# The offsets' convolution on four column quarters, reordered table copies and index steps, and one early gather of zero rows

## The chip, the cores and the metric

The kernel runs on all 8 cores of one Trainium2 chip, and each core computes half the rows of one of four images. The metric is device microseconds of the slowest core. The cores exchange nothing: each reads all four images, because a mean and a variance are taken over the whole batch.

## The reference

Two layers follow each other. The first is a non-local block with a residual; the second is a deformable 3x3 convolution.

```python
# layer 0, x is (4, 128, 48, 48), Ci = 64
g_x, phi_x = maxpool2x2(conv1x1(x, Wg, bg)), maxpool2x2(conv1x1(x, Wp, bp))   # 576 keys
theta_x = conv1x1(x, Wt, bt)                                                  # 2304 queries
a = softmax(einsum('bcn,bcm->bnm', theta_x, phi_x))
y = einsum('bnm,bcm->bcn', a, g_x)
x = batchnorm_train(conv1x1(y, Ww, bw), gamma, beta) + x     # statistics of all four images
# layer 1
om = conv3x3(x, w_off, b_off)                       # 27 channels: 18 offsets, 9 masks
py, px = grid + tap + offset                        # 9 sampling points for each pixel
cols = bilinear_gather(x, py, px) * sigmoid(mask)   # 4 neighbours of each point
out = relu(batchnorm(einsum('bckhw,ock->bohw', cols, w) + b))
```

## The kernel before

**Attention.** The core goes through 72 tiles of 128 queries. TensorE (PE) makes scores and transposes, ScalarE (ACT) the exponentials and the rounded upper part of each weight, VectorE (DVE) maxima, reciprocals and the lower part, GpSimd (POOL) multiplies by the reciprocal (`normalize`, line 1292). All of it is written out by hand, and each engine runs its instructions in the order of its block.

**From attention to the gathers.** When the batch statistics are known, the core's own rows plus one more on either side lie in `xp` (128 channels, padded rows of 49). They are scaled and shifted by ACT (`affine`, line 879) and get the residual from DVE (`residual`, line 1144) in row pieces; POOL does the last piece (lines 1326 and 1328). While this starts, PE runs five 128x512 matmuls that nobody reads (`stay_warm`, line 625).

From `xp` the core builds a table in HBM, `patch_table`: each row holds a pixel's 128 channels and those of the pixel one row below, so that one read of two adjoining rows (2 KB) gives all four neighbours of a sampling point. The 19 tiles of the table are made in six groups of 2, 3, 4, 4, 3 and 3. For each group PE transposes two columns sets (`table_group`, line 642), ACT copies one and DVE the other from PSUM to `stage` (lines 886 and 1151), and SyncE (SP) stores the group as soon as both are copied (line 408). A tile of the table is 128 KB, so the groups are 256, 384, 512, 512, 384 and 384 KB. A group waits for the copies of the group two before it, because PSUM holds two.

**The offsets.** `offset_conv` (line 645) is the 3x3 convolution with 27 output channels, nine taps of K=128 in fp32, for five pieces of the core's 24 rows (`PIECES`: 3, 3, 2, 8 and 8 rows). ACT copies a piece to `om_sb` with the bias (`copy_offsets`, line 893). `turn_offsets` (line 679) turns it by a matmul with the identity, so that pixels come to lie on partitions. DVE computes from it the row numbers of the table (`index`, line 1180) and the corner weights (`weights`, line 1206); ACT the masks (`mask`, line 900). The first piece is done in thirds between table groups 2 to 5.

**The gathers.** POOL waits until all six groups are stored (`tab_stored`) and the first row numbers are there (`idx_ready`), then issues 81 indirect DMAs (line 1341): nine chunks of 128 pixels by nine taps, each 128 rows of 2 KB, into three `patch` buffers. Their completion (`landed`) releases DVE's corner products (line 1245) and sums (lines 1253 and 1258) for groups of taps, ACT's products of one tap (line 912), PE's transposes (line 692) and the output convolution (line 701).

Of the kernel before, what the change touches and what calls it, by code (L numbers as in the profile page):

```python
# [32 lines left out]
U32 = mybir.dt.uint32  # L33
ALU = mybir.AluOpType
ACT = mybir.ActivationFunctionType
# [8 lines left out]
UN = ROWS * W  # L44
# [15 lines left out]
MK = FULL + 1  # L60
KK = 9
PW = W + 1
XP = (H + 2) * PW + CH
# [43 lines left out]
def deformable_nonlocal(nc, x, w_0, w_off, w_conv, base_in, out):  # L107
    ctx = ExitStack()
    with ctx:
        def sb(name, shape, dt=F32, scope=ctx):  # L110
            return scope.enter_context(nc.sbuf_tensor(name, shape, dt))

        def sem(name):
            return ctx.enter_context(nc.semaphore(name))
# [6 lines left out]
            (W0_PG, C), (W0_T, C), (W0_W, C), (W0_I, C), (W0_PAR, PARS)))  # L121
        wo = sb("wo", [C, KK, 3 * KK])
        wd = sb("wd", [C, KK, C])
# [5 lines left out]
        merged = sb("merged", [C, 3 + 6])  # L129
        mv = sb("mv", [C, 2])  # L130
        var2 = sb("var2", [C, 2])
        sd2 = sb("sd2", [C, 2])
# [39 lines left out]
        idx = sb("idx", [CH, TAPS], U32)  # L172
        om_sb = sb("om_sb", [3 * KK, OWN * UN])
        msk = sb("msk", [CH, CHUNKS, KK])
# [34 lines left out]
        pad_zeroed = sem("pad_zeroed")  # L209
        gaps_stored = sem("gaps_stored")  # L210
        pg_done = sem("pg_done")
        pooled = sem("pooled")
# [34 lines left out]
        tab_copied = [sem("tab_copied_act"), sem("tab_copied_dve")]  # L247
        tab_stored = [sem(f"tab_stored{g}") for g in range(NGRP)]
        conv_done = sem("conv_done")
        om_ready = sem("om_ready")  # L250
# [21 lines left out]
        def side(cols, bank=SIDE_BANK):  # L272

            return ps[:, bank, 0:cols]
# [100 lines left out]
        def _(sp):  # L375
# [20 lines left out]
            for b in range(2, B):  # L396
                load_x(b)
            sp.dma_start(wo[:, :, :], w_off).then_inc(w1_loaded, 16)
            sp.dma_start(wd[:, :, :], w_conv).then_inc(w1_loaded, 16)
# [17 lines left out]
        def _(pe):  # L417
# [203 lines left out]

            def stay_warm(count):

                for _ in range(count):
                    pe.matmul(side(4 * C), ident, x_own[:, 0:4 * C], start=True, stop=True)  # L625

            stay_warm(5)

# [15 lines left out]

            def offset_conv(i, part=0, parts=1):


                q0, q1 = PIECES[i]
                n = (q1 - q0) * W
                mms = []  # L650
                for k in (4, 3, 5, 0, 1, 2, 6, 7, 8):
                    dy, dx = divmod(k, 3)
                    lo, hi = q0 + dy, q1 + dy
                    if lo == 0:
                        mms += [(k, W, n, tap_rows(lo + 1, hi, dx)), (k, 0, W, halo[:, 0, dx:dx + W])]
                    elif hi == OWN_ROWS + 2:
                        mms += [(k, 0, n - W, tap_rows(lo, hi - 1, dx)), (k, n - W, n, halo[:, 1, dx:dx + W])]
                    else:
                        mms += [(k, 0, n, tap_rows(lo, hi, dx))]
# [3 lines left out]
                for j in range(len(mms) * part // parts, len(mms) * (part + 1) // parts):  # L663
                    k, lo, hi, rhs = mms[j]
                    mm = pe.matmul(ps[0:3 * KK, OM_BANK[i], lo:hi], wo[:, k, :], rhs,
                                   start=(j == 0), stop=(j == len(mms) - 1))
                if part == parts - 1:
                    mm.then_inc(conv_done, 1)

            def turn_offsets(i):  # L670

                c0, c1 = SETS[i]
                pe.wait_ge(om_ready, PIECE_OF_SET[i])
                for below in range(2):
                    for g in range(2):
                        if tab_bank(g, below) == OMT_BANK[i]:
                            pe.wait_ge(tab_copied[below], NGRP)
                for c in range(c0, c1):
                    tr = pe.matmul(ps[:, OMT_BANK[i], (c - c0) * 3 * KK:(c - c0 + 1) * 3 * KK],
                                   om_sb[:, c * CH:(c + 1) * CH], ident[0:3 * KK, 0:3 * KK], start=True, stop=True)  # L680
                tr.then_inc(omt_done, 1)
# [26 lines left out]

            beside = range(2, 5)
            for g in range(NGRP):  # L710
                table_group(g)
                if g in beside:
                    if g == beside[0]:
                        pe.wait_ge(halo_ready, 1)
                    offset_conv(0, beside.index(g), len(beside))
            turn_offsets(0)
            offset_conv(1)
            offset_conv(2)
# [33 lines left out]
        def _(act):  # L752
# [136 lines left out]
            def copy_offsets(i):  # L889

                q0, q1 = PIECES[i]
                act.wait_ge(conv_done, i + 1)
                act.activation(om_sb[:, q0 * W:q1 * W], ps[0:3 * KK, OM_BANK[i], 0:(q1 - q0) * W], ACT.Identity,
                               bias=par[0:3 * KK, P_BOFF:P_BOFF + 1]).then_inc(om_ready, 1)

# [67 lines left out]
        def _(dve):  # L963
# [297 lines left out]
            dve.wait_ge(w1_loaded, 16 * 3)  # L1261
            for i in range(2):
                index(i)
                weights(i)

# [18 lines left out]
        def _(pool):  # L1284
            pool.memset(zeros[:, :], 0.0).then_inc(pad_zeroed, 1)
            pool.memset(merged[:, 0:1], float((UNITS - 1) * UN)).then_inc(count_set, 1)
            pool.memset(xp[:, :], 0.0).then_inc(pad_zeroed, 1)

            def normalize(n):
# [114 lines left out]
```

## Time and profile before

| | |
|---|---|
| median of 3 runs | 350.11 us (344.61 to 351.08) |
| the profiled execution | 342.88 us |
| its span on the slowest core (core 6) | 341.1 us (other cores 338.7 to 340.6) |
| POOL, share of the chain that ended last | 26%, PE 47% |
| span until the attention's last matmul | about 193 us |
| the 81 gathers on core 6 | from 208.8 us to 331.9 us |

The span is the time from a core's first to its last instruction. The chain that ended last is the path of work followed back from the last instruction, each step to what released it. A row of the timeline gives the start, the duration, the engine, the line of the kernel, the operation, output and input, and in square brackets the idle time before it and what ended it. fp32 matmuls appear as two records for one instruction of the kernel. SPq and POOLq are the parts of an engine that issue DMAs and take waits.

### The profile page before, as it was taken

Reading aid. Unit: us, or ns where it says so; the run is one execution under the profiler, and the core shown is the slowest. Engines: PE = TensorE matmul, PEld = TensorE weight load, DVE = VectorE, ACT = ScalarE, POOL = GpSimd, SP = SyncE. Lnnn points to the kernel's source line nnn. Section 1 sums busy time; section 2 is a strip of 40 time slices with the busy share of each in tenths; the row PEclk is TensorE's granted clock in tenths of the full one; section 3 lists DMA queues with packets and bytes.
Section 4 is the critical chain, followed back from the end, with each engine's and each line's share of the span. In section 5 each row is a group of like instructions: output and inputs, shape, how many; then the busy total and the mean of one; then the engine's idle time right before and its main releaser. Section 6 shows DMA issues by size and latency. Waiting matters only on the chain.

```text
span 341.1 us, 4910 instructions; the slowest of 8 cores (338.7 to 341.1 us)
## 1 busy us (share of the span) xinstructions
PE 262.8 (77%) x1507; PEld 213.0 (62%) x1507; DVE 272.2 (80%) x582; ACT 189.1 (55%) x474; POOL 180.5 (53%) x185
## 2 busy tenths in 40 slices
PE   2999999999999999999999998951122751319575
PEld 1467988999888998889999786340111330104354
DVE  0589999899999999999999677779995585757664
ACT  1377799877897768878888471020222242232253
POOL 5236257432375332224344024787788887878870
PEclk9999999999999999999999999965555767556979
DMA  7365010000100001000000054656555566565561
GB/s 197 117 202 168 4 35 2 3 0 4 35 0 2 0 3 24 13 0 2 1 3 0 0 200 155 188 161 187 161 167 160 173 168 201 158 197 171 162 198 55
DMA packets 10113, 31.34 MB, mean 92 GB/s; under 512 B 1719, under 2 KB 2664, under 8 KB 10088
## 3 DMA queue, kind: packets, MB, share of 16 engines
q0 software_dynamic: 6480, 21.24, 21.8%
q1 hardware_dynamic: 3608, 9.80, 9.5%
q8 instruction: 12, 0.20, 0.2%
q14 instruction: 13, 0.11, 0.1%
HBM read 27.02 MB, written 3.13 MB: 88 GB/s over the span
## 4 chain that ended last, share of the span: by engine, by line
PE 47%; POOL 26%; issue 10%; DVE 8%; DMA 4%; ACT 3%; POOLq 1%; SPq 0%; DVEq 0%; ACTq 0%
POOL patch L1341 26%; PE ps L577 15%; PE ps L509 10%; PE ps L501 9%; DVE e_lo L1060 2%; DMA x_own<-in_x 2%; PE ps L440 2%; PE ps L427 2%; DVE nmax L1042 2%; PE ps L481 1%; PE ps L642 1%; PE ps L442 1%; PE ps L441 1%; PE ps L625 1%; DMA patch<-patch_table,idx 1%
## 5 line engine op out<-in xcount | busy, mean ns | idle before, releaser
L1341 POOL DMA_INDIRECT patch<-patch_table,idx x81 | 98.7, 1219 | 34.1 <-issue 24.4
L1292 POOL TENSOR_SCALAR a_sb<-e_sb,rden 128x640 f32<-128x640 f32 x72 | 57.9, 804 | 90.8 <-DVE rden L1050 90.7
L825 ACT ACTIVATE e_hi<-ps 128x256 fp32r<-128x256 f32 (+1 forms) x144 | 59.8, 438 | 23.5 <-PE ps L509 20.5
L1060 DVE TENSOR_TENSOR e_lo<-ps,e_hi 128x256 fp32r<-128x256 f32 (+1 forms) x144 | 65.4, 482 | 5.5 <-ACT e_hi L825 3.8
L509 PE MATMUL ps<-w,a_sb 128*128 128x128 f32 x360 | 66.8, 274 | 0.5 <-DVE e_lo L1060 0.4
L692 PE MATMUL ps<-w,samp 128*128 128x128 f32 x81 | 21.6, 392 | 57.1 <-DVE samp L1258 56.8
L1245 DVE TENSOR_TENSOR patch<-patch,wts 128x512 f32<-128x512 f32 (+2 forms) x29 | 39.2, 1351 | 25.4 <-DMA patch<-patch_table,idx 25.4
L912 ACT ACTIVATE patch<-patch,wts 128x128 f32<-128x128 f32 x64 | 20.4, 389 | 62.6 <-DMA patch<-patch_table,idx 62.6
L692 PEld LDWEIGHTS ps<-w,samp 128*128 128x128 f32 x81 | 13.2, 194 | 67.0 <-DVE samp L1258 66.1
L1042 DVE TENSOR_REDUCE nmax<-ps 128x1 f32<-128x576 f32 x72 | 53.9, 749 | 0.9 <-PE ps L501 0.4
L813 ACT ACTIVATE e_sb<-ps,nmax 128x576 f32<-128x576 f32 x72 | 53.2, 739 | 2.5 <-DVE nmax L1042 2.4
L501 PE MATMUL ps<-phi,theta 128*128 128x288 f32 x288 | 53.1, 306 | 0.3 <-DVE theta L990 0.2
L509 PEld LDWEIGHTS ps<-w,a_sb 128*128 128x128 f32 x360 | 45.8, 140 | 6.1 <-issue 3.2
L577 PE MATMUL ps<-e_hi,gw_hi 128*128 128x384 f32 x120 | 44.7, 372 | 0.7 <-DVE stats L1069 0.6
L501 PEld LDWEIGHTS ps<-phi,theta 128*128 128x128 f32 x288 | 42.9, 188 | 2.5 <-DVE theta L990 0.8
L701 PE MATMUL ps<-cols,wd 128*128 128x128 f32 (+1 forms) x90 | 29.8, 477 | 8.7 <-ACT cols L923 8.6
L577 PE MATMUL ps<-e_hi,gw_lo 128*128 128x384 f32 x96 | 34.3, 357 | 0.0
L577 PE MATMUL ps<-e_lo,gw_hi 128*128 128x384 f32 x120 | 30.4, 353 | 0.0
L1253 DVE TENSOR_TENSOR sides<-patch 128x1024 f32<-128x1024 f32 (+2 forms) x29 | 26.2, 903 | 5.1 <-ACT patch L912 2.7
L701 PEld LDWEIGHTS ps<-cols,wd 128*128 128x128 f32 x90 | 17.8, 253 | 15.9 <-ACT cols L923 7.4
L1298 POOL TENSOR_TENSOR x_lo<-x_rest,x_hi 128x384 fp32r<-128x384 f32 x18 | 18.0, 1004 | 15.3 <-ACT x_hi L795 14.9
L577 PEld LDWEIGHTS ps<-e_hi,gw_hi 128*128 128x128 f32 x120 | 22.6, 188 | 2.7 <-issue 1.0
(112 smaller groups left out, 374.2 us busy)
## 6 DMA issues: line engine op xcount, KB each, us to landing
x_rest<-in_x SPq DMA_DIRECT2D x6, 576.0 KB, 8.7
patch<-patch_table,idx POOLq DMA_INDIRECT x81, 3.8
patch_table<-stage SPq DMA_DIRECT2D x3, 384.0 KB, 2.5
patch_table<-stage SPq DMA_DIRECT2D x2, 512.0 KB, 3.1
phi<-phi SPq DMA_DIRECT2D x3, 288.0 KB, 3.0
x_own<-in_x SPq DMA_DIRECT2D x1, 576.0 KB, 8.0
wd<-in_w_conv SPq DMA_DIRECT2D x1, 576.0 KB, 10.0
x_own<-in_x SPq DMA_DIRECT2D x1, 384.0 KB, 6.1
```

The source lines that it names most:

```text
L501: return pe.matmul(ps[:, F_BANK[n % 2] + h, 0:MH], theta[:, u, c * CH:(c + 1) * CH], phi[:, u // UPI, part, h * MH:(h + 1) * MH], start=(p ...
L509: return pe.transpose(ps[:, turned_bank(n, part), col:col + CH], a_sb[:, n % 4, at:at + CH], ident)
L577: mm = pe.matmul(attended(u)[:, c0 * CH:c1 * CH], w[:, u // UPI, k, :], e[:, u % 2, k, c0 * CH:c1 * CH], start=(i == 0), stop=(i == len(TE ...
L692: tr = pe.transpose(ps[:, col_bank(n, i), (k - k0) * CH:(k - k0 + 1) * CH], samp[:, n % NCH, k, :], ident)
L701: mm = pe.matmul(ps[:, bank, span], wd[:, k, :], cols[:, u % 2, k, span], start=(k == 0), stop=(k == KK - 1))
L813: act.activation(e_sb[:, n % 4, :].rearrange("p (h m) -> p h m", h=2), ps[:, F_BANK[n % 2]:F_BANK[n % 2] + 2, 0:MH], ACT.Exp, bias=nmax[:, ...
L825: act.activation(e_hi[:, u % 2, k0:k1, span], ps[:, turned_bank(n, part), 0:(k1 - k0) * CH].rearrange("p (k n) -> p k n", n=CH), ACT.Copy) ...
L1042: dve.tensor_reduce(nmax[:, n % 4:n % 4 + 1], ps[:, F_BANK[n % 2]:F_BANK[n % 2] + 2, 0:MH], AX.XY, ALU.max, negate=True).then_inc(nmax_rea ...
L1060: dve.tensor_tensor(e_lo[:, u % 2, k0:k1, span], ps[:, turned_bank(n, part), 0:(k1 - k0) * CH].rearrange("p (k n) -> p k n", n=CH), e_hi[: ...
L1245: dve.tensor_tensor(products, products, wts[:, t0:t0 + 4 * taps].unsqueeze(2).to_broadcast([CH, 4 * taps, C]), ALU.mult)\
L1292: pool.tensor_scalar(a_sb[:, n % 4, :].rearrange("p (h m) -> p h m", h=2), with_twin(e_sb[:, n % 4, :]), rden[:, n % 4:n % 4 + 1], 0.0, AL ...
L1341: pool.indirect_dma_start(patch[:, n % NCH, k].rearrange("p j o -> p (j o)"), None, patches, bass.IndirectOffsetOnAxis(ap=idx[:, n * KK + ...
```

## The change

`offset_conv` no longer writes all its taps to the same 27 partitions of PSUM. The weights are padded with zeros to 32 columns, and the matmuls of a piece go in turn to partitions 0 to 31, 32 to 63, 64 to 95 and 96 to 127, so that each quarter gathers a fourth of the taps. The sum of the four quarters is made by `turn_offsets`, whose identity is replaced by a matrix of four stacked identities (`fold`). `om_sb` grows to 128 partitions. Taps that need a masked edge row come last.

The first piece is no longer cut in thirds: it stands whole after table group 0, and its `turn_offsets` between groups 2 and 3. ACT copies it before the copy of group 2 and loads its sigmoid table after the last copy instead of before group 3's. DVE runs `index(0)` ahead of the second halo mask. The last of the five unread matmuls is half as wide. POOL zeroes the padding and builds `fold` in the attention's 37th tile. Before it waits for the table, POOL issues one indirect DMA of 128 times row 0 (a row of zeros, stored at the start of the program) into the first patch buffer and waits for it.

```diff
-        wo = sb("wo", [C, KK, 3 * KK])
+        wo_padded = sb("wo_padded", [C, KK, QUARTER])      # QUARTER = 32
+        fold = sb("fold", [C, 3 * KK])
...
-            sp.dma_start(wo[:, :, :], w_off).then_inc(w1_loaded, 16)
+            sp.dma_start(wo_padded[:, :, 0:3 * KK], w_off).then_inc(w1_loaded, 16)
...
-            stay_warm(5)
+            stay_warm(4 * C, 4 * C, 4 * C, 4 * C, 2 * C)
...
+                for j, (k, lo, hi, rhs) in enumerate(mms):
+                    p0 = j % 4 * QUARTER
+                    mm = pe.matmul(ps[p0:p0 + QUARTER, OM_BANK[i], lo:hi], wo_padded[:, k, :], rhs,
+                                   start=(j < 4), stop=(j >= len(mms) - 4))
+                    if j >= len(mms) - 4:
+                        mm.then_inc(conv_done, 1)
...
-                                   om_sb[:, c * CH:(c + 1) * CH], ident[0:3 * KK, 0:3 * KK], start=True, stop=True)
+                                   om_sb[:, c * CH:(c + 1) * CH], fold[:, :], start=True, stop=True)
...
-            beside = range(2, 5)
-            for g in range(NGRP):
+            pe.wait_ge(padded, 4)
+            table_group(0)
+            pe.wait_ge(halo_ready, 1)
+            offset_conv(0)
+            for g in range(1, 3):
                 table_group(g)
-                if g in beside:
-                    if g == beside[0]:
-                        pe.wait_ge(halo_ready, 1)
-                    offset_conv(0, beside.index(g), len(beside))
             turn_offsets(0)
+            for g in range(3, NGRP):
+                table_group(g)
             offset_conv(1)
...
                 affine(g)
+                if g == NGRP - 2:
+                    copy_offsets(0)
                 if g >= 2:
                     copy_table(g - 2)
-            preload(ACT.Sigmoid, 2)
             for g in range(NGRP - 3, NGRP):
                 copy_table(g)
-            copy_offsets(0)
+            preload(ACT.Sigmoid, 2)
             mask(0)
...
-            dve.wait_ge(x1_ready, NGRP - 1)
-            mask_halo(OWN_ROWS + 1, 1, P_BOT)
...
+            index(0)
+            dve.wait_ge(x1_ready, NGRP - 1)
+            mask_halo(OWN_ROWS + 1, 1, P_BOT)
+            weights(0)
+            index(1)
+            weights(1)
...
+            def pad_offset_weights():
+
+                pool.memset(wo_padded[:, :, 3 * KK:], 0.0).then_inc(padded, 1)
+                pool.tensor_tensor(fold[:, :], ident[:, 0:3 * KK], ident[:, QUARTER:QUARTER + 3 * KK], ALU.add)                    .then_inc(padded, 1)
+                for q in range(2, 4):
+                    pool.wait_ge(padded, q)
+                    pool.tensor_tensor(fold[:, :], fold[:, :], ident[:, q * QUARTER:q * QUARTER + 3 * KK], ALU.add)                        .then_inc(padded, 1)
...
                 normalize(n)
+                if n == TILES // 2:
+                    pad_offset_weights()
...
             pool.wait_ge(gaps_stored, 16)
+            pool.wait_ge(index_zeroed, 1)
+            pool.indirect_dma_start(patch[:, 0, 0].rearrange("p j o -> p (j o)"), None,
+                                    table[0:PW, :].rearrange("r (e i) -> (r e) i", i=1),
+                                    bass.IndirectOffsetOnAxis(ap=no_index[:, 0:1], axis=0)).then_inc(path_open, 16)
+            pool.wait_ge(path_open, 16)
             for g in range(NGRP):
                 pool.wait_ge(tab_stored[g], 16)
```

On PE, just behind the unread matmuls, these rows stood before. `ps<-w,xp` is a transpose for the table, `wo` marks the offsets' convolution; `x1_ready` is the residual's semaphore, `tab_copied` that of the table copies.

```order
L642 MATMUL ps<-w,xp 128x128 [waits x1_ready,w1_loaded]
L642 MATMUL ps<-w,xp 128x128 x3
L642 MATMUL ps<-w,xp 128x128 [waits x1_ready]
L642 MATMUL ps<-w,xp 128x128 x5
L642 MATMUL ps<-w,xp 128x128 [waits tab_copied_act,x1_ready]
L642 MATMUL ps<-w,xp 128x128 x3
L642 MATMUL ps<-w,xp 128x128 [waits tab_copied_dve]
L642 MATMUL ps<-w,xp 128x128 x3
L665 MATMUL ps<-xp,wo 27x144 [waits halo_ready]
L665 MATMUL ps<-xp,wo 27x144 x2
L665 MATMUL ps<-xp,wo 27x96
```

In the changed kernel the same place of PE reads so, from the first transpose of group 0 to the turn of the first offsets (`fold`); the six split taps and group 1 are left out.

```order
L648 MATMUL ps<-w,xp 128x128 [waits x1_ready,padded,w1_loaded]
L648 MATMUL ps<-w,xp 128x128 x3
L673 MATMUL ps<-xp,wo_padded 32x144 [waits halo_ready]
L673 MATMUL ps<-xp,wo_padded 32x144 x5
...
L648 MATMUL ps<-w,xp 128x128 [waits tab_copied_act,x1_ready]
L648 MATMUL ps<-w,xp 128x128 x3
L648 MATMUL ps<-w,xp 128x128 [waits tab_copied_dve]
L648 MATMUL ps<-w,xp 128x128 x3
L687 MATMUL ps<-fold,om_sb 128x27 [waits om_ready]
L648 MATMUL ps<-w,xp 128x128 [waits tab_copied_act,x1_ready]
```

The convolution moved ahead of groups 1 and 2, and the turn, which stood behind group 5, now stands ahead of group 3 and waits there for ACT's copy.

On POOL, between the last residual piece (L1350) and the first gathers (L1368), the changed kernel has one more DMA.

```order
L1350 TENSOR_TENSOR xp<-xp,x_own 128x6x48 [waits last_affine]
L1357 DMA patch<-patch_table,no_index 128x512 [waits index_zeroed,gaps_stored]
L1368 DMA patch<-patch_table,idx 128x512 [waits tab_stored3,tab_stored4,tab_stored2,tab_stored5,tab_stored1,idx_ready,tab_stored0,path_open]
L1368 DMA patch<-patch_table,idx 128x512 x3
L1368 DMA patch<-patch_table,idx 128x512 [waits idx_ready]
```

The waits for the table moved behind the new DMA, and a wait for that DMA itself joined them.

## Rows read from the trace of the kernel before

**Rows 1.** The page's costliest groups: the gathers, busy us and mean ns, idle before.

```profile
L1341 POOL DMA_INDIRECT patch<-patch_table,idx x81 | 98.7, 1219 | 34.1 <-issue 24.4
```

**Rows 2.** Chain of waits, core 6, attention's end to first gathers: start us, us, what.

```profile
192.77 4.29 PE ps L625 x10
197.06 2.12 PE ps L642 x18
199.17 1.02 PE ps L665 x8
...
201.35 0.61 PE ps L665 x8
...
202.85 0.93 PE ps L665 x8
...
204.71 0.57 DVE stage L1151
...
205.34 2.52 DMA patch_table<-stage
...
208.02 0.80 issue
208.81 1.15 POOL patch L1341
209.97 0.30 issue
210.27 0.95 POOL patch L1341
```

**Rows 3.** Timeline, core 6: DVE and PE in the table stage.

```profile
198.41 1.23 DVE L1144 TENSOR_TENSOR xp<-xp,x_own 128x480 f32<-128x480 f32 x1 [0.27 <-ACT xp L879]
199.56 0.54 DVE L1151 COPY stage<-ps 128x384 f32<-128x384 f32 x1
...
205.16 0.40 PE L679 MATMUL ps<-w,om_sb 27*128 27x27 f32 x2 [0.49 <-ACT om_sb L893]
...
207.34 0.17 DVE L1204 TENSOR_TENSOR idx<-yoff,xoff 128x9 uint32<-128x9 f32 x1
```

**Rows 4.** Busy time by stretch, core 6; the last two columns are DMA share and GB/s.

```profile
201.00:205.70 4.70, 4.21 (x35) 3.27 (x35) 2.16 (x6) 2.07 (x6) 0.00 (x0) 1.00 0.97 390
205.70:206.10 0.40, 0.40 (x5) 0.35 (x4) 0.33 (x3) 0.18 (x1) 0.00 (x0) 1.00 0.01 0
206.10:207.20 1.10, 1.10 (x11) 0.94 (x10) 0.96 (x6) 0.00 (x0) 0.00 (x0) 1.00 0.88 357
...
210.50:212.00 1.50, 1.50 (x6) 0.44 (x5) 1.33 (x7) 0.19 (x1) 1.20 (x2) 1.00 0.57 188
```

**Rows 5.** The page's DMA queues: packets, MB, share of 16 engines' span; q0 carries the gathers.

```profile
q0 software_dynamic: 6480, 21.24, 21.8%
```

**Rows 6.** Timeline of POOL, core 6: the last work ahead of the gathers, small work earlier.

```profile
4.86 0.45 POOL L1308 TENSOR_TENSOR w_split<-w,w_split 128x128 fp32r<-128x128 f32 x1
...
112.45 0.81 POOL L1292 TENSOR_SCALAR a_sb<-e_sb,rden 128x640 f32<-128x640 f32 x1 [1.08 <-DVE rden L1050]
...
198.36 0.77 POOL L1328 TENSOR_TENSOR xp<-xp,x_own 128x288 f32<-128x288 f32 x1
```

**Rows 7.** Timeline, core 6, gathers beside DVE's corner products.

```profile
305.75 0.95 POOL L1341 DMA_INDIRECT patch<-patch_table,idx  x1 [0.30 <-issue]
...
305.83 1.76 DVE L1245 TENSOR_TENSOR patch<-patch,wts 128x1536 f32<-128x1536 f32 x1 [1.72 <-DMA patch<-patch_table,idx]
...
312.58 1.76 DVE L1245 TENSOR_TENSOR patch<-patch,wts 128x1536 f32<-128x1536 f32 x1 [1.46 <-DMA patch<-patch_table,idx]
312.64 2.52 POOL L1341 DMA_INDIRECT patch<-patch_table,idx  x1 [0.31 <-issue]
```

**Rows 8.** Gathers' line on core 3, then core 6: ns min/median/max, first and last start.

```profile
L1341 POOL DMA_INDIRECT patch<-patch_table,idx x81: 942/989/2923, 207.1 to 324.8; - x81
...
L1341 POOL DMA_INDIRECT patch<-patch_table,idx x81: 942/1021/2620, 208.8 to 330.8; - x81
```

More of the change, by code:

```diff
@@ L61 @@
 KK = 9
+QUARTER = C // 4
 PW = W + 1
@@ L130, in deformable_nonlocal @@
         mv = sb("mv", [C, 2])
+        no_index = sb("no_index", [CH, 1], U32)
         var2 = sb("var2", [C, 2])
@@ L172, in deformable_nonlocal @@
         idx = sb("idx", [CH, TAPS], U32)
-        om_sb = sb("om_sb", [3 * KK, OWN * UN])
+        om_sb = sb("om_sb", [C, OWN * UN])
         msk = sb("msk", [CH, CHUNKS, KK])
@@ L210, in deformable_nonlocal @@
         gaps_stored = sem("gaps_stored")
+        index_zeroed = sem("index_zeroed")
+        path_open = sem("path_open")
         pg_done = sem("pg_done")
@@ L248, in deformable_nonlocal @@
         tab_stored = [sem(f"tab_stored{g}") for g in range(NGRP)]
+        padded = sem("padded")
         conv_done = sem("conv_done")
@@ L619, in _, with stay_warm @@
             weigh(UNITS - 1, 0, len(TERMS))
-            def stay_warm(count):
-                for _ in range(count):
-                    pe.matmul(side(4 * C), ident, x_own[:, 0:4 * C], start=True, stop=True)
-            stay_warm(5)
+            def stay_warm(*widths):
+                for width in widths:
+                    pe.matmul(side(width), ident, x_own[:, 0:width], start=True, stop=True)
+            stay_warm(4 * C, 4 * C, 4 * C, 4 * C, 2 * C)
             def table_group(g):
@@ L643, in table_group, with offset_conv @@
                     tr.then_inc(tab_done, 1)
-            def offset_conv(i, part=0, parts=1):
+            def offset_conv(i):
                 q0, q1 = PIECES[i]
                 n = (q1 - q0) * W
-                mms = []
+                whole, split = [], []
                 for k in (4, 3, 5, 0, 1, 2, 6, 7, 8):
@@ L654, in offset_conv @@
                     if lo == 0:
-                        mms += [(k, W, n, tap_rows(lo + 1, hi, dx)), (k, 0, W, halo[:, 0, dx:dx + W])]
+                        split += [(k, W, n, tap_rows(lo + 1, hi, dx)), (k, 0, W, halo[:, 0, dx:dx + W])]
                     elif hi == OWN_ROWS + 2:
-                        mms += [(k, 0, n - W, tap_rows(lo, hi - 1, dx)), (k, n - W, n, halo[:, 1, dx:dx + W])]
+                        split += [(k, 0, n - W, tap_rows(lo, hi - 1, dx)), (k, n - W, n, halo[:, 1, dx:dx + W])]
                     else:
-                        mms += [(k, 0, n, tap_rows(lo, hi, dx))]
+                        whole += [(k, 0, n, tap_rows(lo, hi, dx))]
+                mms = whole + split
                 for h in range(i):
@@ L662, in offset_conv @@
                         pe.wait_ge(om_ready, h + 1)
[L663 to L668, printed above, removed]
+                for j, (k, lo, hi, rhs) in enumerate(mms):
[4 more added lines that the diff above has]
+                        mm.then_inc(conv_done, 1)
             def turn_offsets(i):
@@ L891, in copy_offsets @@
                 q0, q1 = PIECES[i]
-                act.wait_ge(conv_done, i + 1)
-                act.activation(om_sb[:, q0 * W:q1 * W], ps[0:3 * KK, OM_BANK[i], 0:(q1 - q0) * W], ACT.Identity,
-                               bias=par[0:3 * KK, P_BOFF:P_BOFF + 1]).then_inc(om_ready, 1)
+                act.wait_ge(conv_done, 4 * (i + 1))
+                act.activation(om_sb[:, q0 * W:q1 * W], ps[:, OM_BANK[i], 0:(q1 - q0) * W], ACT.Identity,
+                               bias=par[:, P_BOFF:P_BOFF + 1]).then_inc(om_ready, 1)
             def mask(i):
@@ L1261, in _ @@
             dve.wait_ge(w1_loaded, 16 * 3)
-            for i in range(2):
-                index(i)
-                weights(i)
+            index(0)
[4 more added lines that the diff above has]
+            weights(1)
             step(dve.reciprocal(rs2[:, 1:2], sd2[:, 1:2]))
@@ L1287, in _ @@
             pool.memset(xp[:, :], 0.0).then_inc(pad_zeroed, 1)
+            pool.memset(no_index[:, :], 0).then_inc(index_zeroed, 1)
             def normalize(n):
```

## The prediction

> **What bounds the kernel now.** I read the page first. It says that the span falls into an attention of some 193 us, where PE is busy without a break, and a second part in which POOL's gathers lead: 81 of them, 98.7 us busy, plus 24.4 us that stand as "issue" between them [rows 1]. A gather has a pitch of 0.95 + 0.30 = 1.25 us [rows 2], so 81 make 101.3 us, and the rest of the 123.1 us from 208.81 to 331.9 is 21.7 us in which single gathers last longer (98.7 - 81 x 0.95). The change touches none of the 81. What it can move is the time at which they begin, so the stretch between attention and first gather is the one to read.
>
> The chain of waits shows it [rows 2]. PE ends its unread matmuls at 197.06, goes without a gap through transposes and thirds of the convolution until DVE's last table copy (204.71 to 205.28); the store that it releases takes 2.52 us and lands at 207.86; then come 0.80 us of issue and the first gather, which takes 1.15. Read by the chain alone, PE is the bound of this stretch. The next view corrects that. The busy time by stretch [rows 4] shows the DMA engines at a share of 0.97 and 390 GB/s without a break from 201.00 to 205.70, idle for 0.40 us, and busy again from 206.10 to 207.20 with the last group. The 4.70 us at 390 GB/s are 1.83 MB, which is groups 1 to 4 (384, 512, 512 and 384 KB). So the stores queue behind each other, and only 0.40 us of the stretch is DMA time lost to a late last copy.
>
> **The change, part by part.** *PE's order.* Half a matmul less of the unread ones is one of ten records, 4.29 / 10 = 0.43 us, so PE is free at 196.63 instead of 197.06 [rows 2]. A transpose takes 2.12 / 18 = 0.118 us. The first piece's convolution took 1.02 + 0.61 + 0.93 = 2.56 us on one set of columns. No row shows matmuls side by side on four column quarters, so the price lies between 2.56 us (one after the other) and 2.56 / 4 = 0.64 (all at once); I take 1.0, nearer the lower end, as the tile layout gives every group of four its own columns and weights. Then group 0 is done at 197.1, the convolution at 198.1, groups 1 and 2 (14 transposes) at 199.8. PE now waits there for ACT's copy and turns the offsets; that took 0.49 + 0.40 = 0.89 us where it stood before [rows 3]; behind it are queued groups 3 to 5, thus the last three stores. Their 20 transposes take 2.36 us more, 203.05. With DVE's copy of 0.57 right behind them the last store is released at 203.6 instead of 205.3. At 2.56 us for the convolution it would be 205.2, no gain.
>
> TensorE: Matmul & The Clock Gate, in the section Measured speedup vs the span model of the Trainium skill, gives 2.38x for three column tiles. By it the convolution would take 2.56 / 2.38 = 1.08 us (an estimate from that page), 0.08 more than I take; no run so far shows it.
>
> *What the stores make of it.* Releasing the last store 1.7 us earlier can remove no more than the 0.40 us in which the DMA engines were idle [rows 4]. The saturated stretch itself can't begin earlier: it opens with group 1, whose copy by DVE (199.56 to 200.10) stands behind a residual piece that ends at 199.64 and was itself released by ACT [rows 3], and none of this moves. So the table would land at 207.86 - 0.40 = 207.46.
>
> *The gather of zero rows.* POOL is free for it at 199.13 [rows 6]. With the first gather's 0.80 and 1.15 us its descriptors are out at 201.1. The first gather before began at 208.81 and the DMA engines first carried much at 210.5 [rows 2, 4], 1.7 us later; for the new one that means data from about 201.6, in the middle of the saturated stores. Its bytes are 21.24 MB / 81 = 0.262 MB, 0.67 us at 390 GB/s; by the queue's share it costs 0.218 x 341.1 / 81 = 0.92 us of all 16 engines [rows 5]. So it pushes the last store back by 0.67 to 0.92, by nothing if it finds its own room; I take 0.8. The table lands at 208.26, 0.4 later than before. POOL's wait for the zero rows ends well before that, with the data out by about 203, and costs nothing.
>
> The Trainium skill says in DMA: Bandwidth & Descriptors, section Issuing engines are not separate DMA queues, that transfers issued from GpSimd and from SyncE end up on the same 16 engines and interleave. It speaks against hiding this gather behind the stores; without it the sum would be 0.8 us better. The two shares above agree with it.
>
> What the gather may buy is the first gather's extra: 0.80 us of issue against 0.30 elsewhere, and 1.15 us against 0.95, together 0.70 [rows 2]. If the extra belongs to the first indirect DMA, it is now paid while POOL would wait; if it belongs to leaving the long wait, it is paid again. I take 0.7, with 0 as the other end. The first row numbers are no bound: `idx` came at 207.51 [rows 3], 2.2 us after the last copy, and would come at 205.8.
>
> *Work put under cover.* The zeroing and the three small sums on POOL cost at most 0.45 us each, the price of a 128x128 sum, 1.8 together. They lie between two `normalize` in the 37th tile, where POOL stood idle for 1.08 us [rows 6]; without that cover and without PE's lead of two tiles they would cost 0.7. I take 0. The sigmoid's table load moves behind ACT's copies, in the time in which the stores run. `index(1)` and the other pieces are needed nine and more gathers later, over 11 us. The weights' load in shorter pieces is issued early in the attention and needed behind it.
>
> **The sum.** -0.40 (idle DMA time) + 0.8 (zero rows in the stores' way) - 0.7 (first gather) = -0.3 us. The gathers and all behind them shift by that: 342.88 - 0.3 = 342.6 for the profiled execution. The bounds: -1.1 if the zero rows cost the stores nothing; +0.5 if they cost 0.92 and the extra stays; +0.2 if the quarters run one after the other and the rest holds. The three runs have a median of 350.11, 7.2 above the profiled one; carried over, the same difference gives 349.8.
>
> **The rivals.** *PE was the bound after all.* If more than one store at a time gets through, the 1.7 us of the earlier copy count in full, and with 0.7 the gain is 2.4 us: 347.7. For it speaks the chain, against it the 0.97 over 4.7 us. 10%.
>
> *The quarters don't overlap.* PE's stretch stays as long as before, the last copy comes at 205.2 and the idle DMA time absorbs part of the zero rows: about 350.1. 12%.
>
> *The gathers fall out of step with DVE, slower.* A gather that begins just after a corner product waits it out: the one at 312.64 took 2.52 us beside a product from 312.58, while the one that began 0.08 us ahead of its product, at 305.75, took 0.95 [rows 7]. That is 1.57 us on a difference of 0.14. A new start could move more gathers behind their product; six of them would cost 9.4 us, 359. The point from which it decides is 7.0 / 1.57, five gathers. Against it: DVE starts these products when a gather lands, so both shift alike. 10% for more than 1 us of it, half of that beyond the point.
>
> *They fall into better step.* Core 3's 81 gathers begin within 117.7 us of each other, core 6's within 122.0 [rows 8]; the slowest core could come nearer to the fastest, -4.3 us: 345.8. 6%.
>
> *The change as summed* keeps 62%.
>
> **How the numbers follow.** The predicted time is 349.8. Two per cent, about what a measurement of this kernel can tell from no change, are 7.0 us. Only a better step together with PE's full gain would pass that (4%), and only a worse step of five gathers would be slower by as much (5%); 91% stay within. The sum's own range about the median is 349.0 to 350.6. A range for the time must also take in what runs of one and the same kernel show, 342.88 to 351.08: with the bounds it goes from 342.88 - 1.1 = 341.8 to 351.08 + 0.5 = 351.6, and the two faster rivals lie inside.
>
> **What would show it.** Right: the convolution's records of the first piece within about 1 us; the last table copy done near 203.6; the DMA share near 1 from 201 to past 207 without the gap; the table landing near 208.3; 0.30 us of issue and 0.95 us for the first real gather; the same 21 us of long gathers. Wrong: a landing near 206 (the stores were not the limit), a first real gather with 0.80 us again (the extra belongs to the wait), an early gather whose rows take much longer than 0.9 us, or a second part whose length from first to last gather differs by more than 2 us.

## The result, and the profile after

| | before | after |
|---|---|---|
| median | 346.75 us (6 runs, 343.19 to 351.08) | 348.27 us (6 runs, 346.49 to 349.66) |
| profiled execution | 342.88 us | 346.55 us |
| its span, slowest core | 341.1 us | 344.8 us |
| mean span of its eight cores | 340.04 us | 343.29 us |

The ratio is 1.0116 with a 95% interval of 1.0081 to 1.0151: slower by about 1.2%, or 4 us. That lies within the two per cent of the forecast, but it is a loss clear of no change, where the sum promised a small gain. (The ratio leaves disturbed runs out, so it is not the quotient of the two medians.)

The time was lost where the forecast looked, between attention and first gather. This is the chain of waits of the changed kernel on its slowest core, core 0 (start us, us, what), the answer to [rows 2]:

```profile
192.13 3.86 PE ps L631 x10
...
196.02 0.72 PE ps L648 x4
196.74 0.77 PE ps L673 x16
197.51 0.56 PE ps L648 x3
...
199.50 0.40 PE ps L687 x2
199.91 2.43 PE ps L648 x20
...
202.37 0.57 DVE stage L1161
...
203.00 7.47 DMA patch_table<-stage
...
210.62 0.71 issue
211.33 0.95 POOL patch L1368
212.28 0.30 issue
```

L673 is the whole convolution of the first piece: 0.77 us, where its thirds took 2.56 [rows 2]. (The chain counts 16 of its 24 records; the next transposes begin at 197.51 all the same.) The last table copy is done at 202.94. But the store behind it lands 7.47 us after its issue, where it was 2.52. What the DMA engines do meanwhile stands in the busy time by stretch of core 0 (the last two columns are DMA share and GB/s), the answer to [rows 4]:

```profile
201.50:204.50 3.00, 2.18 (x44) 1.81 (x42) 2.61 (x12) 2.78 (x7) 0.00 (x0) 1.00 0.85 134
204.50:208.50 4.00, 3.88 (x45) 1.90 (x46) 3.40 (x22) 0.83 (x3) 0.00 (x0) 1.00 0.99 393
```

For 3 us the engines count as 85% busy and move 134 GB/s; then the stores go on at 393 GB/s, as before the change. What is new in that time is on POOL's timeline (core 0; L1357 is the gather of zero rows):

```profile
199.08 1.16 POOL L1357 DMA_INDIRECT patch<-patch_table,no_index  x1 [0.17 <-issue]
211.33 0.95 POOL L1368 DMA_INDIRECT patch<-patch_table,idx  x1 [11.09 <-DMA patch_table<-stage]
```

The second bracket says that the first real gather waited for the store, not for the row numbers. Nor did it wait for the zero rows themselves: they landed 6.2 us after their issue, and the store at 210.47. The gathers themselves are as they were [rows 1]; this is their line on the page:

```profile
L1368 POOL DMA_INDIRECT patch<-patch_table,idx x81 | 99.7, 1230 | 35.5 <-issue 24.4
```

To compare kernels whose attention ends at slightly different times, I use one measure below, the **start**: from the end of DVE's last BATCH_NORM_STATS2 to the start of the first real gather, as a mean over the eight cores of the profiled execution. On core 0 above it is 211.33 - 192.80 = 18.53 us. The **length** is that from the first real gather's start to the last one's end.

| kernel | start | against which | length | ratio to before |
|---|---|---|---|---|
| before | 15.26 | | 121.6 | |
| after | 18.74 | before +3.48 | 122.4 | 1.0116 (1.0081 to 1.0151) |
| e1_no_zero_gather | 15.05 | before -0.21 | 122.9 | 0.9998 (0.9979 to 1.0016) |
| e3_gather_alone | 18.31 | before +3.05 | 121.8 | 1.0138 (1.0091 to 1.0185) |
| e2_spread_rows | 16.72 | e1 +1.67 | 121.9 | 1.0034 (0.9999 to 1.0070) |
| e9_distinct_rows | 16.46 | e1 +1.41 | 121.5 | – |
| e6_sixteen_rows | 15.35 | e1 +0.30 | 121.2 | – |
| e4_two_zero_gathers | 22.50 | after +3.76 | 121.5 | – |
| e10, cores with one row | 18.50 | e1 +3.45 | 122.1 | – |
| e10, cores with spread rows | 16.73 | e1 +1.68 | 122.2 | – |
| e5_early_in_attention | 14.83 | e1 -0.22 | 121.5 | 1.0012 (0.9975 to 1.0048) |
| e7_more_to_store | 16.02 | e1 +0.97 | 122.0 | – |
| e8_no_quarters | 16.60 | e1 +1.55 | 121.1 | – |

Each start comes from one profiled execution, and a dash stands where there are too few runs for a ratio. The cores of one run differ by 0.2 us in their start before and in e1 by up to 0.9. The lengths of single cores in e1 run from 119.5 to 126.0 us, so a few tenths of a start can't be seen in a ratio.

### The profile page after: what moved, and what is told of

The parts are those of the page before. It is cut to its first block, busy times and chain, and to the rows that moved or that the text cites. A ratio compares the mean times of both kernels' runs of the same rounds, so it can differ in the third digit from the quotient of the medians.

```text
span 344.8 us, 4917 instructions; the slowest of 8 cores (341.3 to 344.8 us)
## 1 busy us (share of the span) xinstructions
PE 248.1 (72%) x1507; PEld 206.5 (60%) x1507; DVE 270.8 (79%) x582; ACT 188.5 (55%) x474; POOL 184.0 (53%) x191
## 4 chain that ended last, share of the span: by engine, by line
PE 44%; POOL 28%; issue 10%; DVE 7%; DMA 5%; ACT 4%; POOLq 1%; SPq 0%; DVEq 0%; ACTq 0%
POOL patch L1368 28%; PE ps L583 15%; PE ps L515 9%; PE ps L507 9%; DMA patch_table<-stage 2%; DVE e_lo L1070 2%; DMA x_own<-in_x 2%; PE ps L446 2%; PE ps L433 2%; DVE nmax L1052 1%; PE ps L487 1%; PE ps L448 1%; PE ps L447 1%; PE ps L631 1%; DMA patch<-patch_table,idx 1%
## 5 line engine op out<-in xcount | busy, mean ns | idle before, releaser
L1368 POOL DMA_INDIRECT patch<-patch_table,idx x81 | 99.7, 1230 | 35.5 <-issue 24.4
L700 PE MATMUL ps<-w,samp 128*128 128x128 f32 x81 | 22.6, 408 | 74.1 <-DVE samp L1266 73.5
L700 PEld LDWEIGHTS ps<-w,samp 128*128 128x128 f32 x81 | 14.0, 203 | 84.1 <-DVE samp L1266 67.5
L709 PE MATMUL ps<-cols,wd 128*128 128x128 f32 (+1 forms) x90 | 27.6, 453 | 9.8 <-ACT cols L932 9.8
L932 ACT ACTIVATE cols<-ps 128x512 f32<-128x512 f32 (+2 forms) x29 | 12.5, 452 | 33.6 <-PE ps L700 29.9
```

The lines of the kernel that those rows point to most:

```text
L700: tr = pe.transpose(ps[:, col_bank(n, i), (k - k0) * CH:(k - k0 + 1) * CH], samp[:, n % NCH, k, :], ident)
L709: mm = pe.matmul(ps[:, bank, span], wd[:, k, :], cols[:, u % 2, k, span], start=(k == 0), stop=(k == KK - 1))
L1368: pool.indirect_dma_start(patch[:, n % NCH, k].rearrange("p j o -> p (j o)"), None, patches, bass.IndirectOffsetOnAxis(ap=idx[:, n * KK + ...
```

## The experiments

**Is it the gather of zero rows?** e1 is the changed kernel without it:

```diff
-            pool.wait_ge(index_zeroed, 1)
-            pool.indirect_dma_start(patch[:, 0, 0].rearrange("p j o -> p (j o)"), None,
...
-            pool.wait_ge(path_open, 16)
```

e3 is the kernel before with nothing but it:

```diff
+            pool.memset(no_index[:, :], 0).then_inc(index_zeroed, 1)
...
+            pool.wait_ge(index_zeroed, 1)
+            pool.indirect_dma_start(patch[:, 0, 0].rearrange("p j o -> p (j o)"), None,
...
+            pool.wait_ge(path_open, 16)
```

> The changed kernel without the gather of zero rows and without POOL's wait for it; all else stays. Theory A (the reads of the one row hold up the table's stores): the stores go through at about 390 GB/s, the table lands 4 us earlier than in the changed kernel, near 206.5, the first real gather starts near 207.5 on average (211.6 over the eight cores in the changed kernel, 208.5 before) and the time falls by about 1 us below the kernel before, ratio 0.994 to 1.000. Theory B (the reordered copies or the column quarters themselves cost the time, by crowding the stores): the landing stays near 210.5 and the ratio near 1.012. If the first gather's extra belongs to the first indirect DMA, it is back: 0.80 us of issue and 1.15 us; if it belongs to the wait, nothing changes but 0.2 us.

> The kernel before with the gather of zero rows (all 128 read row 0) and POOL's wait for it as the only change. Theory A: its reads take 3 to 4 us of the DMA engines while the stores wait, the table lands at 210 to 211.5 in place of 207.9, ratio 1.008 to 1.015. Theory B (the rest of the change is the cause): the table lands at most 0.9 us later, ratio 0.998 to 1.003.

Without it the start falls from 18.74 to 15.05; the gather alone lifts the kernel before from 15.26 to 18.31. The two ratios, 0.9998 and 1.0138, say the same: all of the loss is this one DMA, and the rest of the change is worth nothing that can be measured. The gather costs 3.69 us in the new order (after against e1) and 3.05 in the old (e3 against before); the cores of each kernel lie more than 2 us apart (16.96 to 20.26 and 17.04 to 19.71), so that difference is not shown to be real. The mean granted clock of TensorE, 0.854 in the changed kernel against 0.879 before, is not the cause: e1 has 0.861 without the loss, and e3 has 0.878 with it. Chain of waits of e1, core 2:

```profile
202.97 0.57 DVE stage L1161
...
203.60 3.91 DMA patch_table<-stage
...
207.66 0.80 issue
208.46 1.16 POOL patch L1363
209.62 0.30 issue
209.92 0.95 POOL patch L1363
```

And its busy time by stretch:

```profile
200.50:201.50 1.00, 1.00 (x11) 1.00 (x10) 0.47 (x1) 0.45 (x2) 0.00 (x0) 1.00 0.98 390
201.50:202.00 0.50, 0.50 (x7) 0.50 (x6) 0.44 (x1) 0.27 (x2) 0.00 (x0) 1.00 0.32 123
202.00:206.50 4.50, 3.57 (x60) 2.78 (x63) 3.96 (x21) 2.94 (x7) 0.00 (x0) 1.00 1.00 391
```

The gap that stood ahead of the last store [rows 4] is closed. Another of 0.5 x (1 - 0.32) = 0.34 us has opened behind group 1.

**What of the gather costs so much?** One theory was that the 128 reads of one and the same row queue up at that row. The other was that any gather of 128 rows of 2 KB costs this much among saturated stores. e2 lets the row of the changed kernel's gather depend on the partition, so that 48 different rows of zeros are read:

```diff
-            pool.memset(no_index[:, :], 0).then_inc(index_zeroed, 1)
...
+                pool.tensor_scalar(no_index[:, :], base[:, 0, KK:KK + 1], float(2 * C), 0.0, ALU.mult, ALU.add)\
+                    .then_inc(index_zeroed, 1)
```

e9, made from e2, reads 128 different pieces of 2 KB of the input instead (the index is computed to fit):

```diff
-                                    table[0:PW, :].rearrange("r (e i) -> (r e) i", i=1),
+                                    x.rearrange("b c (n i) -> (b c n) i", i=1),
```

e6 reads row 0 with 16 partitions only:

```diff
-            pool.indirect_dma_start(patch[:, 0, 0].rearrange("p j o -> p (j o)"), None,
...
-                                    bass.IndirectOffsetOnAxis(ap=no_index[:, 0:1], axis=0)).then_inc(path_open, 16)
+            pool.indirect_dma_start(patch[0:16, 0, 0].rearrange("p j o -> p (j o)"), None,
...
+                                    bass.IndirectOffsetOnAxis(ap=no_index[0:16, 0:1], axis=0)).then_inc(path_open, 16)
```

e4 issues the gather of row 0 twice:

```diff
+            for k in range(2):
+                pool.indirect_dma_start(patch[:, 0, k].rearrange("p j o -> p (j o)"), None,
...
-            pool.wait_ge(path_open, 16)
+            pool.wait_ge(path_open, 32)
```

> The changed kernel with the early gather reading 48 different rows of the zeros (row p mod 48 for partition p) in place of row 0 for all 128; the row numbers are made by POOL in the 37th tile. Same count of packets and bytes, same place in the order. Theory A1 (it is the one row, read 128 times, that is slow): its packets fall from 560 to 1600 ns to about 160 to 250 ns, it costs the stores 0.7 to 1.0 us, the first real gather starts near 208.3 and the ratio is 0.996 to 1.003. Theory A2 (any gather between the stores is that slow): packets stay over 500 ns, the first real gather near 211.6, ratio about 1.012.

> The changed kernel with two gathers of zero rows in a row, so that the suspected cost is doubled. Theory A: the stores wait for both, about 3.5 us more, first real gather near 215 on average over the cores, span near 347. Theory B: 0.9 us more at most, first real gather near 212.5.

> The changed kernel with the gather of zero rows for 16 partitions in place of 128, still row 0 for all and still among the stores: an eighth of the reads. Theory A (price goes with the number of reads of the one row): 3.7 us shrink to about 0.5, first real gather 15.3 to 15.6 us after the attention's last statistics (18.7 in the changed kernel, 15.05 without), ratio 0.999 to 1.003. If the price is one of an indirect gather as such: stays near 18.7 and 1.012.

> The changed kernel with the early gather reading 128 different stretches of 2 KB of the input x (stretch number = the partition's pixel number) in place of row 0 of the table; no two partitions share a byte. Reading 48 rows of zeros instead of one left the first real gather 1.67 us later than without any gather (16.72 against 15.05 us after the attention's last statistics), where the prediction's price was 0.67 to 0.92. If the rest is sharing (each zero row is still read up to six times), it falls to 15.7 to 16.0; if a gather beside the stores costs that much whatever it reads, it stays near 16.7.

Both theories hold a part. With 48 or 128 different rows the gather still costs 1.67 or 1.41 us, near twice the 0.8 of the prediction. Reading one row adds 3.69 - 1.67 = 2.0 to 3.69 - 1.41 = 2.3 us to that. With the number of reads the cost of the one row grows: 16 cost 0.30, 128 cost 3.69 and 256 cost 3.69 + 3.76 = 7.45 us, 29 ns for each read in the last two. (The 0.30 is no more than what the cores of one run differ by.) As the bytes grow with the reads, these doses alone don't separate the two parts; spread rows would cost 1.41 to 1.67 of the 3.69 too. I expected e9 at or below 16.0; it came at 16.46, so that sharing rows is not all of it.

The gather's own packets show the same. On core 0 of the changed kernel its 80 packets took 21.4% of the 16 engines' time from 198.0 to 208.5 us, 0.45 us each; with spread rows (e2, core 4) it was 12.5% from 198.0 to 209.0, 0.27 us each. In the kernel before a packet of the gathers took 0.218 x 341.1 x 16 / 6480 = 0.18 us on average [rows 5]. The price follows the packets from core to core: on core 6 the packets of the one row took only 0.25 us, and its start is 16.96; on core 2 they took 0.60, and its start is 20.26.

Busy time by stretch of e2, core 4:

```profile
202.50:204.00 1.50, 1.50 (x38) 1.35 (x37) 1.32 (x4) 1.29 (x3) 0.00 (x0) 1.00 0.93 208
204.00:208.50 4.50, 3.55 (x49) 1.87 (x43) 3.78 (x26) 1.90 (x7) 0.00 (x0) 1.00 1.01 389
```

And of e4, core 6:

```profile
203.00:211.00 8.00, 5.63 (x78) 2.79 (x70) 6.91 (x44) 3.31 (x8) 0.00 (x0) 1.00 0.84 158
```

While gather and stores mix, the engines are counted busy in all three kernels (0.93, 0.85, 0.84), and what differs is what they move and for how long: 208 GB/s for 1.5 us with spread rows, 134 for 3 us with one row, 158 over 8 us with the gather twice. A busy share near 1 is not a rate. In e4 the last store lands after 12.49 us by the chain.

**Do the cores get in each other's way?** In e10 the four even cores read row 0 and the four odd ones spread rows, in the same run.

```diff
-                pool.tensor_scalar(no_index[:, :], base[:, 0, KK:KK + 1], float(2 * C), 0.0, ALU.mult, ALU.add)\
+                pool.tensor_scalar(no_index[:, :], base[:, 0, KK:KK + 1], par[:, P_TOP:P_TOP + 1], float(2 * C), ALU.mult, ALU.mult)\
```

> The changed kernel in which the four even cores read row 0 for all 128 partitions and the four odd cores read 48 different rows of zeros. The price of the one row was 1.9 to 5.2 us from core to core. If it is each core's own affair (its reads of one place wait for each other): even cores 18 to 19 us from the attention's last statistics to the first real gather (mean of the even cores in the changed kernel 18.2), odd cores near 16.7. If the cores slow each other where both read one row: the even cores come down to 17 or less, and if a core's slow reads also hold up its neighbour, the odd ones go above 17.5.

Even cores: 19.13, 18.68, 18.53, 17.64. Odd cores: 17.35, 17.09, 16.30, 16.18. The means are 18.50 and 16.73. The same cores had 18.23 when all eight read row 0 (changed kernel) and 16.65 when all eight read spread rows (e2). So in this one run each core paid for its own reads, and there is no sign that a neighbour's reads add to them. A single core's price does not repeat: core 2 had 20.26 and here 18.68.

**Whose is the first gather's extra?** e5 moves the gather of zero rows into the attention, to a buffer of its own (`aside`, 128 pieces of 256 bytes), long before the stores.

```diff
+                if n == TILES // 2 + 6:
...
+                    pool.indirect_dma_start(aside[:, :], None,
```

> The changed kernel with the gather of zero rows moved into the attention (POOL issues it after the 43rd tile) and into a buffer of its own of 256 B per partition, so it moves 128 x 256 B instead of 128 x 2 KB; POOL waits for it where it did. Theory A (the early gather hurts only because its slow reads lie among the stores): the table lands as without it, 3.9 us after the last store's issue. If the 0.2 us and the 0.1 us that the first real gather lost in the changed kernel (0.95 for 1.16, 0.71 for 0.80) come from any earlier gather, they are lost here too, the second gather starts 0.3 us earlier than in the kernel without a zero gather, ratio 0.996 to 1.000. If they need a gather shortly before, 0.80 and 1.16 are back and the ratio is that without it, 1.000.

POOL's timeline of e5, core 2:

```profile
126.87 1.16 POOL L1342 DMA_INDIRECT aside<-patch_table,no_index  x1 [0.17 <-issue]
...
209.46 1.00 POOL L1370 DMA_INDIRECT patch<-patch_table,idx  x1 [8.43 <-DMA patch_table<-stage]
210.76 0.95 POOL L1370 DMA_INDIRECT patch<-patch_table,idx  x1 [0.30 <-issue]
```

Its chain of waits at the same place:

```profile
205.12 3.47 DMA patch_table<-stage
...
208.75 0.71 issue
209.46 1.00 POOL patch L1370
210.45 0.30 issue
```

The longer time belongs to the first indirect DMA wherever it stands (1.15 to 1.18 us in most kernels, 1.07 with 16 partitions in e6, 1.37 in e3), and the next one takes 0.94 to 1.00. The issue time of the real one goes from 0.80 to 0.71 only, as in the changed kernel: 0.41 us over the usual 0.30 are paid on leaving the wait. So a gather ahead saves 0.09 + 0.21 = 0.30 us in the changed kernel and 0.09 + 0.16 = 0.25 in e5. Placed where nothing is stored it landed after 3.8 us, as the median of the ordinary gathers does, and costs nothing that shows. It carried only an eighth of the bytes, so what 128 reads of 2 KB at one place take without stores beside them is not shown. And the ratio of 1.0012 (0.9975 to 1.0048) doesn't tell its gain from zero.

**Is the DMA rate the limit of the stores, and are the quarters worth anything?** e7 is e1 with group 1 stored a second time, to an unused place:

```diff
+                if g == 1:
+                    sp.dma_start(spare[:, :].rearrange("(p q) e -> p (q e)", p=CH),
+                                 stage[:, t0:t1].rearrange("p q j e -> p (q j e)")).then_inc(spare_stored, 16)
```

e8 is e1 with all taps on the same 27 partitions, in the new order:

```diff
-                    mm = pe.matmul(ps[p0:p0 + QUARTER, OM_BANK[i], lo:hi], wo_padded[:, k, :], rhs,
-                                   start=(j < 4), stop=(j >= len(mms) - 4))
...
+                    mm = pe.matmul(ps[0:3 * KK, OM_BANK[i], lo:hi], wo_padded[:, k, 0:3 * KK], rhs,
+                                   start=(j == 0), stop=(j == len(mms) - 1))
```

> Without the zero gather, and group 1 of the table (384 KB) is stored a second time, to a place in HBM that nobody reads. If the DMA engines limit the table (theory of the prediction), it lands 0.393 MB / 390 GB/s = 1.0 us later, first real gather 16.05 us after the attention's last statistics (15.05 without). If PE's chain up to the last copy limits it, the 1.0 us fit into gaps and it stays at 15.05 to 15.3.

> Without the zero gather, and the convolution again on one set of 27 columns, with the old turn by the identity; the new order of PE, ACT and DVE stays. The first piece should take about 2.5 us in place of 0.77, so that the last copy ends 1.7 us later, near 205.2, while the stores are limited by the DMA engines: first real gather 15.05 to 16.0 us after the attention's last statistics, ratio 1.000 to 1.003. If the quarters' time counts in full: 16.8 us, ratio 1.005.

In e7, 384 KB more at 390 GB/s [rows 4] are 1.01 us, and the start moved by 0.97: what the stores carry counts in full, as far as one run tells (its cores lie between 15.31 and 16.54). In e8 the convolution takes 2.34 us instead of 0.77, 1.57 more, and the start moved by 1.55, nearly all of it. I had expected no more than 16.0 if the DMA rate is the limit; 16.60 is near the 16.8 at which the quarters' time counts in full. Chain of waits of e8, core 1:

```profile
197.63 0.72 PE ps L648 x4
198.35 2.34 PE ps L672 x24
200.68 0.56 PE ps L648 x3
...
205.65 0.57 DVE stage L1159
```

Busy time by stretch of e8, core 1:

```profile
201.50:202.00 0.50, 0.50 (x6) 0.50 (x5) 0.40 (x1) 0.50 (x2) 0.00 (x0) 1.00 0.00 0
202.00:202.50 0.50, 0.50 (x5) 0.34 (x3) 0.28 (x2) 0.50 (x2) 0.00 (x0) 1.00 0.00 0
202.50:203.00 0.50, 0.37 (x4) 0.31 (x3) 0.50 (x2) 0.50 (x2) 0.00 (x0) 1.00 0.00 0
203.00:203.50 0.50, 0.50 (x5) 0.50 (x5) 0.50 (x1) 0.09 (x1) 0.00 (x0) 1.00 0.94 375
...
204.00:208.00 4.00, 4.00 (x35) 3.57 (x35) 3.35 (x13) 2.94 (x7) 0.00 (x0) 1.00 0.88 350
```

Counted from the end of the statistics (194.41 on this core, 193.44 on core 6 before), the last copy of e8 is done at 206.22 - 194.41 = 11.81 us, as before (205.28 - 193.44 = 11.84). Yet its start is 16.60 - 15.26 = 1.34 us later. The stores are what differs: they fill the DMA engines from 203.0, 8.6 us after the statistics, where it was 201.0, 7.6 us after, in the kernel before [rows 4], and 200.5, 7.1 us after, in e1 above (statistics until 193.40 there). Against e1 that is 1.5 us, about the whole difference in start. Against the kernel before it is 1.0, as are the starts of these two cores (16.42 and 15.37): the idle 0.40 us ahead of the last store are gone, but 4.0 x (1 - 0.88) = 0.48 us stand between 204.0 and 208.0 instead. In the new order the whole convolution stands ahead of group 1, so its length delays every store behind group 0.

## Why the prediction was right or wrong

**The failed step is the price of the gather of zero rows**: 0.8 us, with bounds of 0 and 0.92; it cost 3.69 (after against e1), or 3.78 with the 0.09 us of issue that it saves. The place, the mechanism (it pushes the last store back) and the sign of this term were as predicted; its size was off by more than four times, and with it the sign of the whole sum turned. The bounds were no bounds. They came from the gather's bytes at the rate of the stores and from the queue's share of 81 gathers, which read scattered rows and don't run among saturated stores [rows 5]. Of the 3.69 us, 1.41 to 1.67 are what a gather of distinct or spread rows costs among the stores (e9, e2), and the other 2.0 to 2.3 come with reading one row 128 times (after against e2 and e9). No row of before shows either. Of the signs against itself that the prediction named, it is "an early gather whose rows take much longer than 0.9 us" that came: 3 us at 134 GB/s. The rule of the Trainium skill that I weighed (DMA: Bandwidth & Descriptors, Issuing engines are not separate DMA queues) had the right sign; the runs give the interleaving 1.41 to 1.67 us where the rows are not one and the same (e9, e2).

**The first gather's extra**, predicted at -0.7 with 0 as the other end: -0.30. The 0.95 us came as predicted (-0.21, rounded from 1.16), but 0.71 us of issue stayed where 0.30 was predicted, since most of it goes with leaving the wait.

**The idle DMA time**, predicted at -0.40: e1 starts 0.21 earlier, which is little beside the 0.9 by which its cores differ. The gap ahead of the last store is gone, but one of 0.34 us stands behind group 1. A step of this term failed too: "The saturated stretch itself can't begin earlier". It opens 7.1 us after the statistics in e1 and 7.6 in the kernel before, since the residual piece ahead of DVE's copy of group 1 became shorter. The same place in the changed kernel, core 0:

```profile
197.63 0.66 DVE L1154 TENSOR_TENSOR xp<-xp,x_own 128x480 f32<-128x480 f32 x1
197.71 1.21 POOL L1350 TENSOR_TENSOR xp<-xp,x_own 128x288 f32<-128x288 f32 x1
198.44 0.56 DVE L1161 COPY stage<-ps 128x384 f32<-128x384 f32 x1 [0.16 <-PE ps L648]
```

Before, POOL's piece began 0.05 us ahead and took 0.77, and DVE's took 1.23 [rows 3, 6]. Now DVE's begins first and takes 0.66, and POOL's takes 1.21. It is so on all eight cores of either kernel. With the stretch open 0.5 us earlier and the gap of 0.40 closed, the new gap of 0.34 should leave more than 0.21; the rest is not accounted for.

**PE's order** was right. The convolution took 0.77 us for the 1.0 predicted. The last copy is done 10.14 us after the statistics (202.94 - 192.80) instead of 11.84, 1.7 us earlier as worked out. The 1.08 us estimated from the Trainium skill (TensorE: Matmul & The Clock Gate, Measured speedup vs the span model) were further off than the 1.0: with four quarters in place of three column tiles the convolution became 2.34 / 0.77 = 3.0 times as fast (e8, e1).

**The stores as the limit** were right: 1.7 us of earlier copies brought 0.21, 384 KB more cost 0.97. So the rival *PE was the bound* falls. But the time at which the stores begin is set by what stands ahead of group 1, and the prediction took it as fixed: it came 0.5 us earlier in e1 and 1.0 us later in e8.

**Work under cover at 0** holds for POOL's sums, which lie between two `normalize` here (POOL's timeline of the changed kernel, core 0):

```profile
109.97 0.81 POOL L1304 TENSOR_SCALAR a_sb<-e_sb,rden 128x640 f32<-128x640 f32 x1 [0.72 <-DVE rden L1060]
110.71 0.15 POOL L1309 MEMSET wo_padded<- 128x45 f32 x1
110.80 0.25 POOL L1310 TENSOR_TENSOR fold<-w 128x27 f32<-128x27 f32 x1
111.13 0.56 POOL L1313 TENSOR_TENSOR fold<-fold,w 128x27 f32<-128x27 f32 x2
111.87 0.80 POOL L1304 TENSOR_SCALAR a_sb<-e_sb,rden 128x640 f32<-128x640 f32 x1 [0.18 <-DVE rden L1060]
```

The next `normalize` still waits 0.18 us for DVE's reciprocal, so they delayed nothing. The end of the statistics stands at 192.89 us as a mean over the cores, against 193.26 before.

**The rivals.** *The quarters don't overlap* was priced at 0.3 us above the sum (350.1 for 349.8). It didn't come to pass; had it, e8 against e1 shows that it would have cost 1.55, for the reason above. (Its price in the bounds, +0.2 against before, is another one, and the terms themselves give 0.8 - 0.7 = +0.1; none is near the 1.34 of e8 against before.) *Out of step* and *better step* didn't show: the mean lengths are 121.6 and 122.4, inside the 2 us named. Single cores moved more: core 3, the shortest before, went from 118.7 to 122.5 and lost its lead.

**The sum**, up to the second real gather: -0.21 (idle time, e1) + 3.78 (zero rows) - 0.09 - 0.21 (first gather's extra) = +3.27 us, where the prediction had -0.3. The terms are taken from the measured starts, so they must add up to these; the mean span moved by 3.25, a match that owes something to chance, as the statistics ended 0.37 us earlier and the gathers lasted 0.8 longer. The range of 341.8 to 351.6 holds the 348.27 because it took in the spread of the runs, not because the sum was good. That 349.8 came within 1.5 us was luck: the median of three runs on which it rests, 350.11, lies 3.4 us above that of six, 346.75, and hid what the sum missed.

**What stays open.** Why reads of one row are slow while the stores run is not seen in any trace; the packets' times and the cores' independence only place it at each core's own reads. Nor is it shown why spread rows cost 1.4 to 1.7 us where their bytes at the stores' rate are 0.67. The price differs between cores, from 16.96 - 15.05 = 1.9 to 20.26 - 15.05 = 5.2 us. The moment of the issue doesn't explain it: counted from the core's own statistics it is 6.27 to 6.30 us on all eight. No version beat the kernel before by a measurable amount.

## What to carry to other kernels

A dummy DMA is not free because its bytes are few: ask at which addresses it reads and which transfers it mixes with, and price it from a stretch with the same mix, or call the price unknown upward as well. Where stores are limited by the DMA rate, an earlier last piece brings only the idle time ahead of it, while work placed in front of the first large store delays all of them. A warm-up transfer belongs where nothing else is being moved, and what it saves should be measured by itself first: here it was 0.25 to 0.30 us at the gathers, too little to be seen in the time.

## What the runs showed of the hardware that I had not expected

- 128 reads of the same 2 KB among stores cost 3.69 us as a mean over the cores (1.9 to 5.2), 256 reads 7.45 and 16 reads 0.30. 128 different pieces of 2 KB cost 1.41.
- During such a gather the DMA engines count as 85% busy at 134 GB/s, against 393 GB/s at 0.99 right behind it.
- The first indirect DMA of a program took 1.15 to 1.18 us in most kernels (1.07 in e6, 1.37 in e3) and the next one 0.94 to 1.00, even 80 us later (e5). The issue behind the wait for the table took 0.80 us, and 0.71 where an indirect DMA had run before.
- Four column quarters made a convolution of twelve fp32 matmuls 3.0 times as fast (2.34 to 0.77 us).
- Of two residual sums that DVE and POOL began within 0.1 us of each other, the one that began first kept its short time: DVE 0.66 and POOL 1.20 us where DVE was ahead (e1), 1.22 and 0.77 where POOL was (before), on all eight cores of both.
